# First loads of a two-layer gated Mamba/MoE kernel: one semaphore on one queue, or four semaphores on two queues

## What was changed

The seven loads of `ld_p` are dealt out to four semaphores by who reads them: `ld_i` (in-projection weights, first half of the context), `ld_p` (weights of the projections), `ld_t` (identity, `evec`) and `ld_g` (gains). ScalarE issues the loads of identity, `evec` and gains; SyncE issues the others, the in-projection's first. x is loaded in two halves, counted on `ld_x` and `ld_y`.

```diff
+        ld_i, ld_t, ld_g, ld_y = sem("ld_i"), sem("ld_t"), sem("ld_g"), sem("ld_y")
...
-        N_P, N_M = 16 * 7, 16 * 3
+        N_M = 16 * 3
...
         @block.sync
         def _(sp):
-            sp.dma_start(ev[:, :, :, :], evec).then_inc(ld_p, 16)
-            sp.dma_start(in_sb[:, :, :], inT).then_inc(ld_p, 16)
-            sp.dma_start(ctx_sb[:, 0, :], ctxT[:, 0:HT]).then_inc(ld_p, 16)
+            sp.dma_start(in_sb[:, :, :], inT).then_inc(ld_i, 16)
+            sp.dma_start(ctx_sb[:, 0, :], ctxT[:, 0:HT]).then_inc(ld_i, 16)
             sp.dma_start(xp_sb[:, :, :, :], xpT).then_inc(ld_p, 16)
             sp.dma_start(dt_sb[:, :, :], dtT).then_inc(ld_p, 16)
-            sp.dma_start(id_sb[:, :], ident).then_inc(ld_p, 16)
-            sp.dma_start(gains_sb[:, :], gains.broadcast_to([P, 4])).then_inc(ld_p, 16)
             sp.dma_start(ctx_sb[:, 1, :], ctxT[:, HT:2 * HT]).then_inc(ld_c, 16)
-            sp.dma_start(x_sb[:, :, :], x.rearrange("(q p) c -> p q c", p=P)).then_inc(ld_x, 16)
+            for th in range(2):
+                sp.dma_start(x_sb[:, NT * th:NT * (th + 1), :],
+                             x.rearrange("(q p) c -> p q c", p=P)[:, NT * th:NT * (th + 1), :]).then_inc([ld_x, ld_y][th], 16)
...
             def inp(ph, j):
                 ly, pj = ph // 2, 2 * ph + j
                 if pj == 0:
-                    pe.wait_ge(ld_p, N_P)
+                    pe.wait_ge(ld_i, 32)
...
                     pe.wait_ge(u_ready, 2 * ph + 2)
+                    if ph == 0:
+                        pe.wait_ge(ld_p, 32)
...
         @block.scalar
         def _(act):
-            act.wait_ge(ld_p, N_P)
+            nc.scalar.dma_start(id_sb[:, :], ident).then_inc(ld_t, 16)
+            nc.scalar.dma_start(ev[:, :, :, :], evec).then_inc(ld_t, 16)
+            nc.scalar.dma_start(gains_sb[:, :], gains.broadcast_to([P, 4])).then_inc(ld_g, 16)
+            act.wait_ge(ld_g, 16)
             nc.scalar.activation(tg[:, :], gains_sb[:, :], ACT.Tanh).then_inc(tg_ready, 1)
+            act.wait_ge(ld_t, 32)
             nc.scalar.activation(nA[:, :, :, :], ev[:, :, :, AL:AL + DS], ACT.Exp).then_inc(A_ready, 1)
...
-            dve.wait_ge(ld_p, N_P)
+            dve.wait_ge(ld_t, 32)
...
             def moments(ln, th):
                 if ln == 0:
                     dve.wait_ge(ld_x, 16)
+                if ln == 2:
+                    dve.wait_ge(ld_y, 16)
```

## What the kernel has to compute

```python
x = x + tanh(g_xattn[0]) * L0_xattn(ctx, layernorm(x), ...)
x = x + tanh(g_ffn[0])   * L0_ffn(layernorm(x), ...)      # 8 experts, top 2, and a shared one
x = x + tanh(g_xattn[1]) * L1_xattn(ctx, layernorm(x), ...)
x = x + tanh(g_ffn[1])   * L1_ffn(layernorm(x), ...)      # 4-bit weights, 2048 wide

# xattn(hidden_states=ctx, z=layernorm(x)):
x = einsum('bld,ed->bel', hidden_states, in_proj_w)
x = silu(causal_conv4(x, conv_w) + conv_b)
dt_low, Bm, Cm = split(einsum('bdl,ed->bel', x, x_proj_w))
dt = softplus(einsum('brl,dr->bdl', dt_low, dt_proj_w) + dt_proj_b)
# per time step, 16 states: state = state * exp(dt * A) + (dt * u) * B ; y = sum(state * C)
y = (y + D * x) * silu(z)
```

## Baseline

| | |
|---|---|
| median of 3 runs | 512.38 us (510.67 to 513.64) |
| the profiled execution | 513.7 us, span 511.6 us, mean granted TensorE clock 0.969 |
| TensorE busy | 469.7 us, 92% |
| VectorE busy | 397.8 us, 78% |
| GpSimd busy | 310.9 us, 61% |
| ScalarE busy | 274.6 us, 54% |
| DMA | 54.41 MB, mean 106 GB/s |

### One profiled run, no edit

How to read it: one execution, slowest core, us unless ns; L and a number is a source line. 1 busy time by engine, 2 the same in 40 slices (tenths; PEclk the granted TensorE clock), 3 DMA queues, 4 the chain that set the end, 5 groups by cost and what they waited for, 6 DMA issues and landing times. The chain is left out here.

```text
span 511.6 us, 4912 instructions
## 1 busy us (share of the span) xinstructions
PE 469.7 (92%) x1360; PEld 248.4 (49%) x1360; DVE 397.8 (78%) x503; ACT 274.6 (54%) x435; POOL 310.9 (61%) x267
## 2 busy tenths in 40 slices
PE   3997998299999998999999998999999999999995
PEld 1332442164443443444444444355666566788883
DVE  2499999778997998998989997987898952444442
ACT  2884885243434624443262374477998734555541
POOL 0168998547985666654656875844687662455540
PEclk9979999859998999999999999999999999999998
DMA  7257758214462445224545522233344100100001
GB/s 208 71 167 254 237 177 231 78 63 125 149 190 69 141 106 167 76 69 118 160 130 154 177 86 82 83 97 90 104 135 121 53 0 0 43 0 0 1 0 41
DMA packets 34298, 54.41 MB, mean 106 GB/s; under 512 B 5528, under 2 KB 11336, under 8 KB 34272
## 3 DMA queue, kind: packets, MB, share of 16 engines
q1 hardware_dynamic: 34272, 54.12, 35.6%
HBM read 52.75 MB, written 1.34 MB: 106 GB/s over the span
## 5 line engine op out<-in xcount | busy, mean ns | idle before, releaser
L908 POOL TENSOR_TENSOR hC<-hs,Cs 128x512 f32<-128x512 f32 x128 | 197.8, 1560 | 71.4 <-DVE hs L1028 34.4
L1028 DVE TENSOR_TENSOR_SCAN hs<-dA,dBu 128x512 f32<-128x512 f32 x128 | 151.6, 1213 | 6.4 <-ACT dA L755 0.4
L755 ACT ACTIVATE dA<-delta,nA 128x510 f32<-128x510 f32 x128 | 87.1, 687 | 95.9 <-DVE hs L1028 95.3
L567 PE MATMUL Y<-hC,id_sb 128*128 128x512 f32 x256 | 120.7, 600 | 5.3 <-POOL hC L908 5.2
L649 PE MATMUL PB<-xT,wr 128*128 128x512 f32 x384 | 98.6, 405 | 2.2 <-DVE xT L1072 1.0
L645 PE MATMUL PB<-early,w_sb 128*128 128x512 f32 (+1 forms) x208 | 96.8, 610 | 3.5 <-DVE xT L1072 1.9
L1021 DVE TENSOR_TENSOR dBu<-du,Bs 128x1024 f32<-128x1024 f32 x64 | 90.0, 1407 | 1.7 <-DMA Bs<-rows 1.5
L649 PEld LDWEIGHTS PB<-xT,wr 128*128 128x128 f32 x384 | 71.5, 188 | 24.8 <-issue 7.3
L679 PE MATMUL DN<-act_t,w_sb 128*128 128x512 f32 (+1 forms) x168 | 79.9, 606 | 1.0 <-issue 1.0
L567 PEld LDWEIGHTS Y<-hC,id_sb 128*128 128x128 f32 x256 | 47.9, 191 | 66.8 <-issue 50.6
L645 PEld LDWEIGHTS PB<-early,w_sb 128*128 128x128 f32 (+1 forms) x208 | 39.1, 190 | 55.1 <-issue 49.4
(11 more groups left out here) (119 smaller groups left out, 426.3 us busy)
## 6 DMA issues: line engine op xcount, KB each, us to landing
Bs<-rows SPq DMA_DIRECT2D x64, 256.0 KB, 4.0
Cs<-rows SPq DMA_DIRECT2D x64, 256.0 KB, 4.1
cbs<-rows SPq DMA_DIRECT2D x8, 256.0 KB, 3.5
w_sb<-in_w1T SPq DMA_DIRECT2D x4, 396.0 KB, 5.7
w_sb<-in_w3T SPq DMA_DIRECT2D x4, 396.0 KB, 4.4
w_sb<-in_w2T SPq DMA_DIRECT2D x6, 256.0 KB, 4.5
x_sb<-in_x SPq DMA_DIRECT2D x1, 1024.0 KB, 7.8
pk<-in_pkG SPq DMA_DIRECT2D x4, 256.0 KB, 2.7
```

Of the source, the lines that this page charges most:

```text
L567: nc.tensor.matmul(Y[j][:, :], id_sb[:, :], hC[:, j, s % RC, :], start=False, stop=(n == DS - 1)).then_inc(y_done[j], 1)
L755: nc.scalar.activation(dA[j][:, :].rearrange("p (b l) -> p b l", b=HB)[:, :, 1:L], delta[:, ph % 2, j, :].rearrange("p (b l) -> p b l", b= ...
L908: nc.gpsimd.tensor_tensor(hC[:, j, s % RC, :], hs[:, s % RH, j, :], Cs[:, s % RBC, :], ALU.mult).then_inc(hc_ready, 1)
L1028: nc.vector.tensor_tensor_scan(hs[:, s % RH, j, :], dA[j][:, :], dBu[:, s % RU, j, :], 0.0, ALU.mult, ALU.add).then_inc(h_ready, 1)
```

## On the chip

The kernel needs nearly the same time, 0.43% less.

The changed kernel takes 510.66 us (median of 15 runs, 508.74 to 511.93); the kernel before, timed beside it, 512.82 us (15 runs, 510.22 to 514.89). The ratio is 0.9957, with a 95% interval of 0.9940 to 0.9973: 2.2 us, or 0.43%, faster. The profiled execution took 511.51 us, with a span of 509.7 us and a mean granted TensorE clock of 0.968; before, 513.7 us, 511.6 us and 0.969.

A forecast was written before the change was run, and what follows sets the result against it. The prediction took only loads to bound the kernel's first microseconds. Moving the first matmul from 7.7 to 5.1 us takes 2.6 us off 512.38 us, giving 509.8 us, range 508.3 to 511.3 us.

The forecast's parts named there:

- The matmul waits for a load that it doesn't read: TensorE's first matmul: waited 7.7 us for the gains' broadcast load, seventh on one semaphore, read only by ScalarE's tanh.
- The whole schedule shifts with the first matmul: First matmuls through first scan at 28.51 us: all hangs on the first matmul in fixed order, so everything shifts.
- The start after the change: First matmul of the changed kernel: data there at 3.7 us, 1.1 us for completion, rounded up to 5.1 us.
- the sum: Estimate at the first matmul: load times add to a start at 5.1 us; 7.7 - 5.1 = 2.6 us off.
- the small loads and the slow start: First loads: two small loads (0.11 MB) beside the matmul's two, and slow first slots, add some 0.7 us.
- The 1.1 us: Completion of the matmul's loads: 2.7 us to land, less 0.9 us before first byte and 0.7 us of data.
- a row of loads called lone: Profile's DMA issue row, from which the prediction took 2.7 us for a lone 256 KB load to land.
- the time before the first byte: Lone 256 KB load: 0.9 us before its first byte, taken off its 2.7 us landing time.
- The start before the change: First matmul of the kernel before: 7.7 us, from which the predicted new start of 5.1 us was subtracted.
- the bound of 0.5%: Whole kernel's time: faster by over 0.5% given 0.50, within 0.5% 0.45, slower by over 0.5% 0.05.
- The halves of x and the second queue: First loads: x's halves off the path, its statistics behind VectorE's convolution; three small loads moved to ScalarE. No separate size.
- The other side: TensorE's clock: one more 12.8 us slice at 5 tenths loses about 5 us, near 515 us; slower by over 0.5%: 0.05.

## Review

### Why the prediction was right, and by how much its terms were off

The main cause of the measured gain of 2.2 us is the wait: before, the first matmul waited on one semaphore for seven loads, of which it reads two. With the semaphores dealt out by reader and nothing else changed, the kernel took 510.44 us against 512.66 us before, a ratio of 0.9966 (interval 0.9947 to 0.9985). With the new queues, the new order and x in halves, but every engine waiting for all seven loads, it took 512.85 us, a ratio of 1.0007 (0.9990 to 1.0025). The same is seen inside single executions: in the four profiles in which the matmul waited for its own two loads and nothing else, the last of the seven was counted in on its semaphore 1.4 to 2.6 us after the matmul had started.

*The matmul waits for a load that it doesn't read.* Right, and the load is the one that the prediction named, the broadcast of the gains. The row of the wait alone doesn't show that, as on a semaphore of several loads it named the last one issued. The packets do: in two profiles of the kernel before, the gains' packets of 16 bytes ended at 7.38 and 6.73 us and the matmul started at 7.72 and 7.08. With the semaphores alone dealt out, the gains were the last of the seven too, at 6.23 us.

*The whole schedule shifts with the first matmul.* Right. The start moved by 2.45 us, the first scan by 2.48, the last store by 2.14. With the first matmul held back to 10.56 us, 5.29 us later than in the changed kernel, the last store came 5.89 us later. From first matmul to first scan it was 20.3 to 21.4 us in all eight profiles taken, and nearly all of that spread is the time of one pair of matmuls, 1.02 to 1.91 us. So a start that is only some tenths of a microsecond sooner can be lost again: in the run in which every engine waited for all seven loads, the matmul started 0.62 to 1.26 us sooner than before, and the time shows none of it.

*The start after the change.* Predicted 5.1 us, measured 5.27 and 4.96 in two profiles. That the sum came out so close was partly luck, as its terms were off both ways. The data were taken to be there at 3.7 us, with 0.7 us for the small loads and the slow start; the slots of the profile reach the bytes of the four loads only near 4.4 us, as the first three moved 38, 40 and 56 GB/s. Behind that the prediction allowed 1.4 us, 1.1 for the completion and 0.3 of rounding up; 0.9 us passed (5.27 - 4.4). The 1.1 us had been worked out from a row of loads called lone, but it is a median over four of which the first took 6.1 us, and that row doesn't hold the 0.9 us that was taken off for the time before the first byte; behind the gains' last packet only some 0.35 us passed before the matmul started.

*The start before the change.* 7.7 us came from one execution; a second profile of the same kernel started at 7.08 us. From the means of two profiles each, 7.40 and 5.12 us, the sum would have been 2.3 us and not 2.6; measured are 2.2. The interval of the measured gain, 1.4 to 3.1 us, holds all three, so it is not shown that this term made the gain too large.

*The predicted time.* 509.8 us against 510.66, inside the range. Half of the difference is the gain, 2.6 against 2.2 us, the other half the time before, which was 512.38 us over three runs and 512.82 over fifteen beside the changed kernel. At 0.43% the gain fell under the bound of 0.5%; the prediction gave the two sides of that bound nearly even odds, and the interval (0.27% to 0.60%) holds the bound.

*The halves of x and the second queue.* The prediction called the halves off the path: with x whole and all loads from one queue, the matmul's two at its head, the kernel took 510.57 us, ratio 0.9955 (0.9939 to 0.9971), as fast as the changed kernel at 0.9957. The second queue, which the prediction let stand as part of the change, brings nothing measurable either; the two were taken away together.

*The other side.* The prediction's strongest way to a slower kernel was one more slice of low granted clock. It did not come: the clock's dip was there before and after (8, 5, 9 tenths in three slices, then 7, 6, 9), with mean granted clocks of 0.969 and 0.968.

### What to carry to other kernels

Count loads by who reads them first. Here one semaphore for seven loads made each reader wait for the slowest of them, a load of 2 KB that the first matmul doesn't read; as that matmul headed one chain of dependent work, a start 5.29 us later was paid in full at the end. Spreading the issue over two queues and cutting a load in halves brought nothing here, neither while the readers waited for all seven loads (ratio 1.0007) nor when they no longer did (0.9957 with, 0.9955 without). And the first loads landed at different times from execution to execution, by up to 0.64 us: take them from more than one profile before working out a gain of this size.

### What was not expected of the hardware

The first loads land differently from execution to execution: the first matmul's start was 7.72 and 7.08 us in two profiles of the kernel before, 5.27 and 4.96 us in two of the changed one. That is 0.64 and 0.31 us against a gain of 2.2, and the times of one kernel spread by 3 to 5 us (510.22 to 514.89 before, 508.74 to 511.93 after).

The smallest load landed last in the kernel before: the gains are 2 KB in 128 rows of 16 bytes, issued at 3.40 us, and their packets ran from 5.01 to 7.38 us in one profile and from 5.10 to 6.73 in the other, beside larger loads.

Behind the first fast slots the DMA rate falls to 61 to 170 GB/s for four or five slots, in the changed kernel (101, 67, 78, 71, 167) as with one queue (122, 68, 61, 158), just where the loads with small rows are in flight: the gains' packets ran from 3.98 to 6.11 us in the one and from 3.93 to 5.37 in the other. No run tells whether they are the reason, and in these two kernels the first matmul no longer waits for those bytes.
